# Tensor-product layer: weights handled in place in PSUM, the degree as a 513th message column, one set of banks for the sums

## What was changed

The weights of a macro get one of two pairs of PSUM banks (3 and 4, 6 and 7) in turn. ScalarE scales two of the four weight blocks in place there instead of into SBUF, and VectorE writes its product for the second block in place. Message rows get a 513th column that is set to 1.0 once, so that its sum is the degree; the degree's own matmuls and additions go. The sum of a macro is taken in two matmuls, of 256 and 257 columns, into two banks (2 and 5) that every macro uses, so it waits for the addition of the macro just before, not of the one before that. TensorE's order in a turn is changed: two chunks of the sum stand before layer 1, one between layers 1 and 2, one behind layer 2 (before: one, one, two). Layer 3 waits for the messages of two macros earlier (before: for the reading of the weights of the macro just before), and ScalarE's scaling no longer waits for VectorE.

```diff
-        big = sb("big", [P, 4 * Q * D])
+        big = sb("big", [P, 4 * Q * D + 2 * Q])
...
-            wac = work[:, 1536:2048].rearrange("p (q a n) -> p q a n", q=Q, a=2)
-            wb = work[:, 2048:2304].rearrange("p (q n) -> p q n", q=Q)
...
-            msg = [big[:, u * 2048:(u + 1) * 2048].rearrange("p (q c h n) -> p q c h n", q=Q, c=4, h=2)
-                   for u in range(2)]
-            psW = ps[:, 3:5, :].rearrange("p b c -> p (b c)").rearrange("p (q k n) -> p q k n", q=Q, k=4)
-            psDeg = [ps[:, 2, 0:1], ps[:, 7, 0:1]]
+            MW = 2 * D + 1
+            rows_m = [big[:, u * Q * MW:(u + 1) * Q * MW].rearrange("p (q w) -> p q w", q=Q) for u in range(2)]
+            msg = [t[:, :, 0:2 * D].rearrange("p q (c h n) -> p q c h n", c=4, h=2) for t in rows_m]
+            psW = [ps[:, b:b + 2, :].rearrange("p b c -> p (b c)").rearrange("p (q k n) -> p q k n", q=Q, k=4)
+                   for b in (3, 6)]
+            parts_m = (slice(0, D), slice(D, MW))
+            psM = [ps[:, 2, 0:D], ps[:, 5, 0:MW - D]]
             acc = acc_raw[:, :, 0:2 * D]
+            acc_m = acc_raw[:, :, 0:MW]
...
             def layer_3(e, m):
                 e.wait_ge(s["g2"], m.done())
-                e.wait_ge(s["wr"], m.done(1))
+                e.wait_ge(s["msg"], m.done(2))
                 for t in range(2):
                     for half in (0, MUL):
                         q = half // MUL * 2 + t
-                        last = T.matmul(psW[:, q].rearrange("p k n -> p (k n)"),
+                        last = T.matmul(psW[m.v][:, q].rearrange("p k n -> p (k n)"),
                                         h2[half:half + MUL, t * P:(t + 1) * P], fc3[half:half + MUL, :],
                                         start=True, stop=True)
...
-                    e.wait_ge(s["flush"], m.done(2))
-                T.matmul(psDeg[m.v], top(oh[:, m.u, q, :]), top(ones[:, 0:1]), start=(q == 0), stop=(q == Q - 1))
-                ins = T.matmul(ps[:, 5 + m.v, :], oh[:, m.u, q, :],
-                               msg[m.v][:, q].rearrange("p c h n -> p (c h n)"),
-                               start=(q == 0), stop=(q == Q - 1))
+                    e.wait_ge(s["flush"], m.done(1))
+                for part, to in zip(parts_m, psM):
+                    ins = T.matmul(to, oh[:, m.u, q, :], rows_m[m.v][:, q, part], start=(q == 0), stop=(q == Q - 1))
...
                     transposes(e, M(2))
                     sums(e, M(0), 0)
+                    sums(e, M(0), 1)
                     layer_1(e, M(2))
-                    sums(e, M(0), 1)
+                    sums(e, M(0), 2)
                     layer_2(e, M(2))
-                    sums(e, M(0), 2)
                     sums(e, M(0), 3)
                     layer_3(e, M(2))
...
                 e.wait_ge(s["w"], m.done())
-                e.wait_ge(s["wr"], m.done(1))
                 for q in range(Q):
-                    last = A.activation(wac[:, q], psW[:, q, 0:3:2, :], ACT.Copy, scale=r_sb[:, m.u, q, 2:3])
+                    w = psW[m.v][:, q, 0:3:2, :]
+                    last = A.activation(w, w, ACT.Copy, scale=r_sb[:, m.u, q, 2:3])
...
-                k_wb = c(V.tensor_tensor(wb, psW[:, :, 1, :], y[:, :, 0:MUL], ALU.mult))
+                wa, wb, wc, wd = (psW[m.v][:, :, k, :] for k in range(4))
+                k_wb = c(V.tensor_tensor(wb, wb, y[:, :, 0:MUL], ALU.mult))
                 c.wait(k_dot)
-                V.tensor_tensor(o[:, :, 0, 1, :], psW[:, :, 3, :], dot, ALU.mult)
-                V.tensor_tensor(o[:, :, 0, 0, :], wac[:, :, 0, :], y[:, :, 0:MUL], ALU.mult)
-                V.tensor_tensor(o[:, :, 1:4, 1, :], bcast(wac[:, :, 1, :], 2, [P, Q, 3, MUL]), yv, ALU.mult)\
-                    .then_inc(s["wr"], 1)
+                V.tensor_tensor(o[:, :, 0, 1, :], wd, dot, ALU.mult)
+                V.tensor_tensor(o[:, :, 0, 0, :], wa, y[:, :, 0:MUL], ALU.mult)
+                V.tensor_tensor(o[:, :, 1:4, 1, :], bcast(wc, 2, [P, Q, 3, MUL]), yv, ALU.mult)
...
-                dj, aj = deg[:, bass.ds(j, 1)], acc[:, bass.ds(j, 1), :]
-                V.tensor_tensor(dj, dj, psDeg[m.v], ALU.add)
-                V.tensor_tensor(aj, aj, ps[:, 5 + m.v, :], ALU.add).then_inc(s["flush"], 1)
+                for part, of in zip(parts_m, psM):
+                    aj = acc_m[:, bass.ds(j, 1), part]
+                    last = V.tensor_tensor(aj, aj, of, ALU.add)
+                last.then_inc(s["flush"], 1)
...
-                c(V.memset(deg[:, :], 0.0))
+                for t in rows_m:
+                    c(V.memset(t[:, :, 2 * D:MW], 1.0))
...
-                c(V.tensor_scalar(deg[:, :], deg[:, :], 1.0, None, ALU.max))
+                c(V.tensor_scalar(deg[:, :], acc_m[:, :, 2 * D], 1.0, None, ALU.max))
```

More of the change, by code:

```diff
@@ L1797, in layer1 @@
             project("p1", 2, qz, loads, groups, evac, store_rows(y1, D), prepare=split)
-            s = stages("e1", "oh", "tr", "at", "h1", "g1", "h2", "g2", "w", "wac", "wr", "msg", "sum", "flush")
+            s = stages("e1", "oh", "tr", "at", "h1", "g1", "h2", "g2", "w", "wac", "msg", "sum", "flush")
             s_rec = [sem(f"e1_rec{u}") for u in range(U)]
@@ L1996, in pool @@
             def pool(e):
-                G.memset(acc, 0.0).then_inc(S("zeroed"), 1)
+                G.memset(acc_m, 0.0).then_inc(S("zeroed"), 1)
                 macro_loops(3, pool_a, lambda e, M: pool_a(e, M(3)))(e)
```

## The program it belongs to

```python
h = silu(edge_attr @ fc_w1 / sqrt(8)); h = silu(h @ fc_w2 / sqrt(64)); w = h @ fc_w3 / sqrt(64)
wA, wB, wC, wD = split(w, 4, axis=1)
es = ys[dst]; ev = yv[dst]
m0a = wA * es * sh0
m0b = wD * einsum('eud,ed->eu', ev, sh1) * INV_SQRT3
m1a = wB[:, :, None] * es[:, :, None] * sh1[:, None, :]
m1b = wC[:, :, None] * ev * sh0[:, :, None]
ns = segment_sum(concatenate([m0a, m0b], 1), src)
nv = segment_sum(concatenate([m1a, m1b], 1), src)
deg = segment_sum(ones, src)
# then ns, nv times rsqrt(max(deg, 1)), products with w2_s and w2_v, a norm
```

## Baseline

| what | us |
|---|---|
| median of three executions | 8569.07 |
| the profiled execution, its own time | 8571.34 |
| its span in the profile | 8569.6 |
| TensorE busy in the span | 5843.4 (68%) |
| VectorE busy in the span | 5927.1 (69%) |
| GpSimd busy in the span | 5990.6 (70%) |
| sums' matmuls (line 1887), first to last start | 3649.0 to 5102.4 |
| mean of one of their float32 weight loads (128x128) | 0.193 |

### Its profile

How to read it: one execution, slowest core, us unless ns; L and a number is a source line. 1 busy time by engine, 2 the same in 40 slices (tenths; PEclk the granted TensorE clock), 3 DMA queues, 4 the chain that set the end, 5 groups by cost and what they waited for, 6 DMA issues and landing times. The chain is left out here.

```text
span 8569.6 us, 123746 instructions
## 1 busy us (share of the span) xinstructions
PE 5843.4 (68%) x26560; PEld 3639.2 (42%) x26561; DVE 5927.1 (69%) x16480; ACT 2386.9 (28%) x6577; POOL 5990.6 (70%) x6236
## 2 busy tenths in 40 slices
PE   5100056666666666599999996999999998555554
PEld 2000034444444444344444444666666665333333
DVE  7000068888888888588888877999999998323224
ACT  0000033333333333223333332444444443000000
POOL 5777767777777777488888873666666665777773
PEclk8555567777677777799999998999999999777776
DMA  2000033333333334233223352444444444333344
GB/s 87 18 1 1 1 100 104 104 104 104 104 104 104 104 104 104 54 85 85 84 84 84 85 71 76 125 125 126 126 126 125 125 125 96 113 104 104 105 102 52
DMA packets 406141, 779.80 MB, mean 91 GB/s; under 512 B 195938, under 2 KB 225356, under 8 KB 405196
## 3 DMA queue, kind: packets, MB, share of 16 engines
q0 software_dynamic: 279488, 712.60, 31.8%
q1 hardware_dynamic: 126348, 64.59, 2.6%
HBM read 736.75 MB, written 40.07 MB: 91 GB/s over the span
## 5 line engine op out<-in xcount | busy, mean ns | idle before, releaser
L1846 POOL DMA_INDIRECT gat<-y,rec_sb_s x892 | 1196.6, 1341 | 271.6 <-issue 268.9
L959 POOL DMA_INDIRECT gat<-kv,rec_sb_d x896 | 872.4, 974 | 412.7 <-issue 205.8
L1398 POOL DMA_INDIRECT gat<-kv,rec_sb_s x900 | 861.5, 957 | 399.0 <-issue 314.2
L2115 POOL DMA_INDIRECT gat<-x,rec_sb_d x892 | 848.0, 951 | 313.7 <-issue 261.7
L1594 DVE TENSOR_REDUCE small<-ps 128x2 f32<-128x1024 f32 x884 | 1041.2, 1217 | 0.4 <-PE ps L1462 0.3
L434 POOL DMA_INDIRECT rec_d<-small x784 | 769.7, 982 | 324.9 <-issue 246.9
L2130 PE MATMUL ps<-gat,oh 128*128 128x256 f32 x1760 | 640.1, 529 | 519.2 <-DMA gat<-x,rec_sb_d 398.7
L1887 PE MATMUL ps<-big,oh 128*128 128x512 f32 x1760 | 944.6, 636 | 0.0
L489 POOL DMA_INDIRECT rec_s<-wts,rows x784 | 772.1, 985 | 240.9 <-issue 237.4
L994 PE MATMUL ps<-work,oh 128*128 128x128 bf16 x896 | 97.7, 238 | 1182.8 <-DVE oh L1156 1181.5
L1005 PE MATMUL ps<-qz,work 128*128 x1792 | 746.9, 589 | 143.7 <-issue 143.7
(11 more groups left out here) (279 smaller groups left out, 13519.0 us busy)
## 6 DMA issues: line engine op xcount, KB each, us to landing
gat<-kv,rec_sb_s POOLq DMA_INDIRECT x900
gat<-kv,rec_sb_d POOLq DMA_INDIRECT x896
rec_sb_s<-rec_s SPq DMA_DIRECT2D x448, 32.0 KB, 2.2
gat<-y,rec_sb_s POOLq DMA_INDIRECT x892
gat<-x,rec_sb_d POOLq DMA_INDIRECT x892
rec_d<-small POOLq DMA_INDIRECT x784, 2.1
rec_s<-wts,rows POOLq DMA_INDIRECT x784, 2.6
rec_s<-gat SPq DMA_DIRECT2D x4, 1808.0 KB, 16.9
```

Source lines behind the costliest of these rows:

```text
L959: e.indirect_dma_start(out=gat[:, m.u, q, :], out_offset=None, in_=table, in_offset=bass.IndirectOffsetOnAxis(ap=r_sb[:, m.u, q, 0:1].bitc ...
L1398: e.indirect_dma_start(out=gat[:, m.u, q, :], out_offset=None, in_=table, in_offset=bass.IndirectOffsetOnAxis(ap=r_sb[:, m.u, q, 0:1].bitc ...
L1846: e.indirect_dma_start(out=rows_y[m.u][:, q, :], out_offset=None, in_=y1, in_offset=bass.IndirectOffsetOnAxis(ap=r_sb[:, m.u, q, 0:1].bitc ...
L2115: e.indirect_dma_start(out=gat[:, m.u, q, 0:D], out_offset=None, in_=x3, in_offset=bass.IndirectOffsetOnAxis(ap=r_sb[:, m.u, q, 0:1].bitca ...
```

## Forecast, written ahead of the run

The prediction took TensorE to bound the edge loop: 6.60 us a turn would fall to about 6.0, and 0.6 us times 220 turns is 132 us less, giving 8437 us, range 8398 to 8500.

## On the chip

The edit saved 1.3% of the run time.

The changed kernel takes 8461.7 us (median of six executions, 8459.16 to 8463.36) against 8569.94 us before (also six, with the three of the table among them). The ratio is 0.9872, with a 95% interval of 0.9859 to 0.9885: 108 us less, faster by 1.3%.

What follows compares the result with a forecast made beforehand.

Steps and rivals of the forecast that it cites:

- TensorE bounds the loop; VectorE is next: Tensor-product layer's edge loop: TensorE, busy 291.76 of 300 us, sets the 6.60 us turn; VectorE follows at 5.9 us.
- The new order removes a wait of 0.18 us for ScalarE: TensorE's turn: two chunks of the sum ahead of the first layer remove its 0.18 us wait for ScalarE.
- The degree's products go, and sixteen passes of 256 columns make 3.4 to 3.9 us: TensorE's sum: four degree products go; sixteen instructions take 3.4 us, loads hidden, or 3.9, against about 4.1 for four chunks.
- The added weight loads: TensorE's sum: splitting each 512-column product adds eight float32 weight loads a turn, 0.19 us each.
- The sum's lower end: TensorE's whole turn: lower end of the forecast 5.8 to 6.2 us, instead of 6.60.
- The strongest way to the other side: TensorE's sum: the eight added weight loads don't hide, a turn needs some 7.2 us, about 8705 us; slower 0.06.
- One set of sum banks makes no new wait to speak of: Sum banks: the next sum waits for the addition, but third-layer products (1.14 us) and the transpose cover most of it.
- GpSimd's gathers set nothing, and moving the scaled weights out of SBUF was off the path: Edge loop: gathers are three turns ahead and set nothing; storing scaled weights and waiting for their reading were off the path.

## Afterwards

### Why the prediction was right, and where it was not

The main cause: TensorE set the turn of this loop, 6.60 us, and the change shortens TensorE's turn to 6.09 us, 0.51 us in each of 220 turns; the kernel fell by 108 us, from 8569.94 to 8461.7 us. In steps: TensorE's new order gave 49 us, dropping the degree's own products 79 us more, and carrying the degree in a split sum took 19 us back. The whole of it could only count because the in-place weights shortened GpSimd's gathers at the same time: with all else of the change kept but the scaled weights and their product in SBUF, the kernel took 8589.08 us, more than the 8574.09 us of the kernel before beside it.

- *TensorE bounds the loop; VectorE is next.* Right. TensorE was busy 291.76 of 300 us and is now busy 300.00, at the full granted clock. VectorE's busy time, forecast as 5.9 us a turn, is 287.36/300 of 6.09 us, 5.83 us.
- *The new order removes a wait of 0.18 us for ScalarE.* Right. The order alone, on the kernel before, gave 8522.38 us, 49 us less. The idle time of 0.18 us times 220 is 40; the wait cost 0.23 us from start to start. In the changed kernel it is worth more: with the old order put back it took 8528.86 us, 67 us above it.
- *The degree's products go, and sixteen passes of 256 columns make 3.4 to 3.9 us.* Right as a range; the middle was too low, and this is the term that was mis-sized. The passes take 3.83 us, 0.24 us each, so the turn came out at 6.09 and not 6.0 us, and the gain at 108 and not 132 us. The added weight loads are the smaller part of it: with one product of 512 columns per chunk, eight loads fewer and no degree, the sum still took 3.73 us a turn (the kernel 8442.89 us), so carrying the degree by a split costs 0.10 us a turn, 19 us. The rest is that the pace of layer 2 (0.43 us for two passes), from which the term was worked out, is not reached in the sums; why is open. The degree's own products had cost more: with them and the new order, on the kernel before, the four chunks took 4.08 us a turn (the kernel 8522.38 us), 79 us above the one without. The sum's lower end was rounded up, its terms (6.60 less 0.18 and 0.7) give 5.7 and not 5.8 us. The strongest way to the other side, that the loads don't hide and TensorE needs 7.2 us, didn't happen.
- *One set of sum banks makes no new wait to speak of.* Right. TensorE's timeline has no idle time in front of a sum; the additions (0.76 us) are done while TensorE works on layer 3 and the transpose.
- *GpSimd's gathers set nothing, and moving the scaled weights out of SBUF was off the path.* Right for the kernel before, wrong for the changed one, and the step that failed in the reasoning. In-place scaling put alone into the kernel before took 8569.79 us, no change. But GpSimd had been occupied for the whole stage (1196.6 us busy and 271.6 us between gathers in a stage of 1453 us), because a gather that starts while VectorE runs products with both operands in SBUF ends only 0.82 us after them: 2.62 instead of 0.95 us. It kept pace with a turn of 6.60 us, and with the 6.35 us of the new order alone, but not with one of 6.09. With all else of the change and the products' weights in SBUF the gathers' mean was 1356 ns and VectorE waited for rows; in PSUM it is 1017 ns. The gathers were not three turns ahead either. The program lets them be, but in the trace of before the last gather of a macro ended about 6 us, less than a turn, before the product that reads it (one at 4299.02 us for a product at 4305.07 us). I had read the gathers as ahead because VectorE didn't wait for them; the row to read was that GpSimd waited for nothing either.

The Trainium skill, in "SBUF — State Buffer", section "Who interferes with whom", says that a VectorE instruction with two SBUF inputs contends with a GpSimd instruction that reads SBUF, and that one with at most one SBUF input, outside the modes that use two ports, does not. The traces agree: 2.63 us for the gather under two such products, 0.94 us under the same products with one operand in PSUM.

### What to carry to other kernels

Look for engines that wait for nothing: one that is full and just keeps pace shows there with its own issuing alone, nobody waits for it, and it can become the limit when the first limit is moved. A part of a change that is worth nothing by itself (8569.79 us) can be what lets the other parts count (8461.7 against 8589.08 us), so undo parts from the finished kernel as well as adding them to the old one. Where gathers are issued from GpSimd beside VectorE products, try an operand in PSUM instead of SBUF: here it cost VectorE nothing (0.95 us either way) and brought the gathers' mean from 1356 to 1017 ns. And price a wait by the distance of starts: the idle time shown, 0.18 us, was less than the 0.23 us that the wait cost.

### What the runs showed of the hardware that was not expected

A gather that starts as VectorE begins two products of 768 columns with both operands in SBUF ends 0.82 us after the second of them (2.63 us against 0.95), while the products themselves keep their 0.95 us. The other way round nothing is lost: in the kernel before a product that starts at 4305.07 us, under a gather that runs from 4304.74 to 4305.69 us, keeps its 0.95 us as well. With one operand in PSUM the product also takes 0.95 us, and the gather under it 0.94 us. Two float32 passes of 256 columns, each with a weight load (0.19 us) in front, take 0.47 us of TensorE in the sums (eight in 1.89 us), against 0.45 us for one pass of 512 columns (four in 1.81 us): the added load is nearly hidden. Two passes of 256 columns in layer 2 take 0.43 us.
